# One fusion step with sampled attention on one core: scores and attention one round earlier, and another order of the last stage

**Profiler page.** How to read it: one execution, slowest core, us unless ns; L and a number is a source line. 1 busy time by engine, 2 the same in 40 slices (tenths; PEclk the granted TensorE clock), 3 DMA queues, 4 the chain that set the end, 5 groups by cost and what they waited for, 6 DMA issues and landing times.

```text
span 892.7 us, 12783 instructions
## 1 busy us (share of the span) xinstructions
PE 675.9 (76%) x3889; PEld 479.9 (54%) x3889; DVE 693.3 (78%) x1709; ACT 321.7 (36%) x828; POOL 497.6 (56%) x526
## 2 busy tenths in 40 slices
PE   5477676667777668876767777686778987899997
PEld 4366575456656646754656576465657644233322
DVE  6697977897888878788877987897888587477644
ACT  1143224224322422332233224134322365457664
POOL 4777777777777777777777777777760000000000
PEclk9587989998798989879997977899699998699999
DMA  7343343334334333433343343333330000245755
GB/s 219 91 154 105 102 152 106 103 104 151 106 106 135 119 104 106 153 105 103 101 150 105 106 153 105 102 105 106 106 100 1 1 0 1 52 104 142 174 132 149
DMA packets 32478, 96.38 MB, mean 108 GB/s; under 512 B 9788, under 2 KB 9868, under 8 KB 31176
## 3 DMA queue, kind: packets, MB, share of 16 engines
q0 software_dynamic: 24896, 67.35, 25.1%
q1 hardware_dynamic: 7344, 28.54, 11.3%
q10 hardware_dynamic: 216, 0.22, 0.1%
HBM read 93.49 MB, written 2.58 MB: 108 GB/s over the span
## 4 chain that ended last, share of the span: by engine, by line
POOL 51%; issue 18%; PE 18%; DVE 10%; ACT 1%; DMA 1%; POOLq 1%; SPq 0%; DVEq 0%; ACTq 0%
POOL gath L723 51%; PE b_v L425 3%; PE b_kv L413 3%; PE b_aux L447 2%; PE b_w L447 1%; DVE gathw L1412 1%; PE b_smp L862 1%; DMA xref<-x_ref 1%; PE b_aux L380 1%; PE b_aux L432 1%; PE b_aux L376 1%; PE b_smp L425 1%; DVE q_all L581 1%; PE b_aux L401 1%; PE b_aux L795 1%
## 5 line engine op out<-in xcount | busy, mean ns | idle before, releaser
L723 POOL DMA_INDIRECT gath<-x_pairs,row x512 | 487.8, 953 | 163.3 <-issue 155.4
L1412 DVE TENSOR_TENSOR gathw<-gath,b_w 128x512 f32<-128x512 f32 x256 | 158.7, 682 | 98.8 <-DMA gath<-x_pairs,row 98.3
L911 PE MATMUL b_smp<-w_early,gathw 128*128 128x128 f32 x1024 | 165.9, 316 | 78.9 <-DVE gathw L1412 78.9
L911 PEld LDWEIGHTS b_smp<-w_early,gathw 128*128 128x128 f32 x1024 | 133.9, 161 | 123.3 <-DVE gathw L1412 114.8
L922 PE MATMUL b_kv<-w_late,smpT 128*128 128x128 f32 x512 | 119.4, 320 | 101.4 <-DVE h_all L1315 100.7
L922 PEld LDWEIGHTS b_kv<-w_late,smpT 128*128 128x128 f32 x512 | 91.7, 224 | 119.2 <-issue 104.9
L965 ACT ACTIVATE smpT<-b_smp 128x512 f32<-128x512 f32 x64 | 38.2, 597 | 180.4 <-PE b_smp L911 180.0
L1309 DVE TENSOR_REDUCE ho<-av 128x64 f32<-128x512 f32 x66 | 64.0, 970 | 0.0
L923 PE MATMUL b_v<-w_late,smpT 128*128 128x128 f32 x256 | 60.6, 326 | 0.0
L1099 ACT ACTIVATE prob<-score 128x64 f32<-128x64 f32 x64 | 16.4, 256 | 108.1 <-DVE score L1320 106.4
L923 PE MATMUL b_kv<-w_late,smpT 128*128 128x128 f32 x256 | 54.2, 297 | 0.0
(11 more groups left out here) (371 smaller groups left out, 1233.4 us busy)
## 6 DMA issues: line engine op xcount, KB each, us to landing
gathw<-rout_out SPq DMA_DIRECT2D x54, 256.0 KB, 5.4
xref<-x_ref SPq DMA_DIRECT2D x9, 1024.0 KB, 5.8
gath<-x_pairs,row POOLq DMA_INDIRECT x512, 2.8
tokens_out<-h_all SPq DMA_DIRECT2D x9, 256.0 KB, 2.2
w_late<-late SPq DMA_DIRECT2D x1, 2089.5 KB, 12.4
w_early<-early SPq DMA_DIRECT2D x1, 424.0 KB, 3.8
rout_out<-xref ACTq DMA_DIRECT2D x9, 24.0 KB
txt_cat<-txt_table,txt_row POOLq DMA_INDIRECT x5, 6.6
```

The source lines that it names most:

```text
L723: pool.indirect_dma_start(dst, None, table, bass.IndirectOffsetOnAxis(ap=index.bitcast(U32), axis=0), engine_sem=index_used).then_inc(done ...
L911: last = pe.matmul(b_smp[:, j * 128:(j + 1) * 128], gathw[:, c % 2, k, j * 128:(j + 1) * 128], ident, is_transpose=True, start=(k == 0), s ...
L1412: dve.tensor_tensor(gathw[:, c % 2, :, j * 128:(j + 1) * 128].rearrange("p k (n c) -> p n k c", n=2), gath[:, c % RING, two, :].rearrange( ...
```

**Starting point.**

| | before |
|---|---|
| median of 3 runs | 897.38 us (891.92 to 900.24) |
| the profiled execution | 894.84 us, its span 892.7 us |
| TensorE (PE) busy | 675.9 us, 76% |
| VectorE (DVE) busy | 693.3 us, 78% |
| ScalarE (ACT) busy | 321.7 us, 36% |
| GpSimd (POOL) busy | 497.6 us, 56% |
| mean granted clock of TensorE | 0.885 |

**Computes.**

```python
# per image: 1024 queries, 8 heads, 8 points each
q_feat  = bilinear_sample(feature_map, ref)
queries = q_feat @ W_q.T
h       = gelu(layer_norm(q_feat @ W_o1 + b_o1, ln_g, ln_b))
off     = (h @ W_o2 + b_o2) * 4.0
sampled = bilinear_sample(feature_map, ref + off * scale)      # 8 points a query
keys, values = sampled @ W_k.T, sampled @ W_v.T
attn = softmax(queries . keys / sqrt(dh)) over the 8 points
h    = sum(attn * values)
# all tokens, image and text
u = layernorm(h)
h = h + _lmm(nWs, nbs, u @ Wq)     # nWs, nbs: one AdamW step on the gradients of all tokens
h = h + combined(layernorm(h))     # router, top 2 of 6 experts, each of three layers
```

**Modification.** In the image loop VectorE calls `scores_and_attention` at the end of a round, not after the weighing. It takes the scores of the round's own chunk, from keys made in this round, and the attention of the chunk before. ScalarE's exponential moves to the end of its round. The move of the queries to `qry` comes at the start of the image, a wait on `weighed` is put ahead of the copy of the weights, and one of the two drain rounds after the images falls away. In the last stage the lists of the rounds name the same work in another order; the diff shows a part of TensorE's list, and the other two are changed in the same way.

```diff
...
-                     0: ([], [("va", 5)], []),
-                     1: ([("z2", 7)], [], [("z2", 8), ("r3", 0)]),
-                     2: ([], [("lg", 2)], []),
-                     3: ([("rb", 3), ("rb", 4)], [("rb", 5), ("rh", 3)], []),
-                     5: ([("ce", 6)], [("va", 6), ("r3", 1)], []),
-                     6: ([], [("lg", 3)], [("rh", 4), ("rh", 5), ("lg", 4), ("lg", 5)]),
-                     7: ([("r3", 2), ("ce", 7)], [("va", 7)], []),
-                     8: ([], [("ce", 8)], []),
-                     9: ([], [("va", 8)], []),
-                     10: ([], [("r3", 3), ("r3", 4)], []),
-                     11: ([], [("r3", 5)], []),
...
+                     1: ([("va", 5), ("lg", 1)], [], [("z2", 7), ("r3", 0)]),
+                     2: ([], [], [("lg", 2), ("rb", 3)]),
+                     3: ([], [], [("rh", 3)]),
+                     4: ([("z2", 8), ("rb", 4)], [("lg", 3), ("rh", 4), ("r3", 1), ("rb", 5)], []),
+                     5: ([], [], [("rh", 5)]),
+                     6: ([], [], [("r3", 2), ("lg", 4)]),
+                     8: ([("lg", 5), ("ce", 6)], [("va", 6), ("ce", 7), ("ce", 8)], []),
+                     9: ([], [("va", 7), ("va", 8)], []),
+                     10: ([], [], [("r3", 3)]),
+                     11: ([("r3", 4)], [], []),
+                     12: ([("rb", 6), ("rb", 7)], [], []),
...
@@ -707,9 +709,10 @@
                                           "normed", "sg1_done", "sg2_done", "dz2_done", "dz1_done")]):
                 sp.sem_inc(s, PRIME)
 
-            for s in (keys_read, scored, exped, sem("bias_summed")):
+            for s in (keys_read, scored, exped):
+                sp.sem_inc(s, PRIME)
+            for s in (attended, sem("bias_summed")):
                 sp.sem_inc(s, PRIME - 1)
-            sp.sem_inc(attended, PRIME - 2)
             with sp.Fori(0, IMAGES) as i:
                 sp.wait_ge(ref_weighed, i * PAIRS + (PRIME + PAIRS))
                 sp.dma_start(xref[:, :, :, :, :].rearrange("p j k n c -> p (j k n c)"),
@@ -1090,27 +1093,24 @@
                                      h_all[:, bass.ds(i, 1), :].rearrange("p a n -> p (a n)"))
 
                 for r in range(CHUNKS):
+                    if r == 0:
+                        act.wait_ge(keys_read, i * CHUNKS + PRIME)
+                        act.wait_ge(read("qry"), i + (PRIME + 1))
+                        copy(qry[:, :], qry_next[:, :]).then_inc(qry_moved, 1)
                     parts(EARLIER.get(r, []))
                     act.wait_ge(summed, i * CHUNKS + (PRIME + r + 1))
                     act.wait_ge(kv_made, i * CHUNKS + (PRIME + r - 1))
                     copy(smpT[:, r % 2, :], b_smp[:, :]).then_inc(smp_copied, 1)
-                    c = (r - 1) % CHUNKS
-                    act.wait_ge(scored, i * CHUNKS + (PRIME + r))
-                    act.activation(prob[:, c % 2, :, :], score[:, c % 2, :, :], ACT.Exp, scale=DH ** -0.5
+                    parts(LATER.get(r, []))
+                    act.wait_ge(scored, i * CHUNKS + (PRIME + r + 1))
+                    act.activation(prob[:, r % 2, :, :], score[:, r % 2, :, :], ACT.Exp, scale=DH ** -0.5
                                    ).then_inc(exped, 1)
-                    if r == 0:
-
-                        act.wait_ge(read("qry"), i + (PRIME + 1))
-                        copy(qry[:, :], qry_next[:, :]).then_inc(qry_moved, 1)
-                    parts(LATER.get(r, []))
                     if r == 7:
 
                         act.activation(par("lossw"), par("lossw"), ACT.Copy, bias=MAX_ALR / C, scale=0.0
                                        ).then_inc(sem("lossw_set"), 1)
             act.sem_clear(s_act)
             chain[0] = 0
-            act.wait_ge(scored, IMAGES * CHUNKS + PRIME)
-            act.activation(prob[:, 1, :, :], score[:, 1, :, :], ACT.Exp, scale=DH ** -0.5).then_inc(exped, 1)
             last_now = lambda name: PRIME + IMAGES + 1
             mlp_part("bias_sums", None, None, None, None)
             act.wait_ge(sem("mean_done"), PRIME + IMAGES + 1)
@@ -1285,22 +1285,22 @@
 
 
 
-                c, a = (r - 1) % CHUNKS, (r - 2) % CHUNKS
+                c, a = r % CHUNKS, (r - 1) % CHUNKS
                 sc, pr = score[:, c % 2, :, :], prob[:, a % 2, :, :]
-                if r <= CHUNKS:
-                    dve.wait_ge(kv_made, base + r)
+                if r < CHUNKS:
+                    dve.wait_ge(kv_made, base + r + 1)
                     dve.tensor_tensor(qk[:, :].rearrange("p (n c) -> p n c", n=POINTS),
                                       b_k[:, :].rearrange("p (n c) -> p n c", n=POINTS),
                                       qry[:, c * C:(c + 1) * C].unsqueeze(1).broadcast_to([P, POINTS, C]), ALU.mult
                                       ).then_inc(keys_read, 1)
-                dve.wait_ge(exped, base + (r - 1))
+                dve.wait_ge(exped, base + r)
                 total = step(dve.tensor_reduce(ha[:, 1, :], pr.rearrange("p n h -> p h n"), AX, ALU.add))
                 weighed_values = step(dve.tensor_tensor(
                     av[:, :].rearrange("p (m d) -> p m d", d=DH),
                     b_v[a % 2][:, :].rearrange("p (m d) -> p m d", d=DH),
                     bc(pr.rearrange("p n h -> p (n h)"), DH), ALU.mult))
-                if r <= CHUNKS:
-                    dve.wait_ge(keys_read, base + r)
+                if r < CHUNKS:
+                    dve.wait_ge(keys_read, base + r + 1)
                     raw = step(dve.tensor_reduce(sc.rearrange("p n h -> p (n h)"),
                                                  qk[:, :].rearrange("p (m d) -> p m d", d=DH), AX, ALU.add))
                 dve.wait_ge(s_dve, total)
@@ -1419,9 +1419,6 @@
                     if r == 3:
                         points_round("gelu_arg", now, None)
                     if r == 1:
-                        dve.wait_ge(qry_moved, i + (PRIME + 1))
-                    scores_and_attention(r, i * CHUNKS + PRIME, slot(i) if r < 2 else slot(i + 1))
-                    if r == 1:
                         add_bias_sums(i + PRIME)
                         add_grads(i + (PRIME + 1))
                     if r == 0:
@@ -1437,6 +1434,7 @@
                         sync()
                         rows_live(0, now)
                     if r == 7:
+                        dve.wait_ge(weighed, i * (PAIRS * CHUNKS) + (2 * PRIME + PAIRS * CHUNKS))
                         step(dve.tensor_copy(wts[:, :, :].rearrange("p n k -> p (n k)"),
                                              wts_next[:, :, :, :].rearrange("p n a b -> p (n a b)")))
                         dve.wait_ge(issued_b, i + (PRIME + 1))
@@ -1444,10 +1442,13 @@
                         dve.wait_ge(rows_b, i + (PRIME + 2))
                         step(dve.tensor_scalar(row_base[:, :], row_base[:, :], float(H * W), None, ALU.add))
                         mlp_round(r, now, slot(i))
+                    if r == 0:
+                        dve.wait_ge(qry_moved, i + (PRIME + 1))
+                    scores_and_attention(r, i * CHUNKS + PRIME, slot(i) if r < 1 else slot(i + 1))
                 sync()
             dve.sem_clear(s_dve)
             steps[0] = 0
-            for r in range(CHUNKS, CHUNKS + 2):
+            for r in range(CHUNKS, CHUNKS + 1):
                 scores_and_attention(r, (IMAGES - 1) * CHUNKS + PRIME, h_all[:, SLOTS, :])
             dve.wait_ge(attended, IMAGES * CHUNKS + PRIME)
             last_now = lambda name: PRIME + IMAGES + 1
```

More of the change, by code:

```diff
@@ L230, in build @@
         LAST, y_last = UNITS - EPAIRS, e1_bank[:, 0:COLS]
-        PE_ROUNDS = {-1: ([("z1", 0), ("z1", 1), ("z1", 2), ("z1", 3), ("z2", 0), ("z1", 4), ("z1", 5), ("z2", 1), ("z2", 2), ("ce", 0), ("va", 0), ("z2", 3), ("ce", 1), ("z2", 4), ("z2", 5), ("ce", 2), ("va", 1), ("va", 2), ("rb", 0), ("ce", 3), ("z1", 6), ("rh", 0), ("ce", 4), ("lg", 0), ("va", 3), ("z1", 7), ("rb", 1), ("rb", 2), ("z1", 8), ("rh", 1), ("rh", 2), ("va", 4), ("lg", 1), ("ce", 5), ("z2", 6)], [], []),
-                     0: ([], [("va", 5)], []),
-                     1: ([("z2", 7)], [], [("z2", 8), ("r3", 0)]),
-                     2: ([], [("lg", 2)], []),
-                     3: ([("rb", 3), ("rb", 4)], [("rb", 5), ("rh", 3)], []),
-                     5: ([("ce", 6)], [("va", 6), ("r3", 1)], []),
-                     6: ([], [("lg", 3)], [("rh", 4), ("rh", 5), ("lg", 4), ("lg", 5)]),
-                     7: ([("r3", 2), ("ce", 7)], [("va", 7)], []),
-                     8: ([], [("ce", 8)], []),
-                     9: ([], [("va", 8)], []),
-                     10: ([], [("r3", 3), ("r3", 4)], []),
-                     11: ([], [("r3", 5)], []),
[L244 to L266, removed]
@@ L267, in build @@
```

(28 more changed lines are left out.)

**Estimate beforehand.** GpSimd's gathers bound the image phase before; after, a chain inside each round leaves no slack. Plus 8 to 24 us, minus 2 to 3 (drain) and roughly 2 (last stage), gave 908 us, range 887 to 930; slower by over 1%: 0.53.

**After the run.** Change in run time: +6.2%.

The changed kernel takes 951.99 us (949.86 to 955.42, four runs) against 897.27 us: the ratio is 1.062, with a 95% interval of 1.056 to 1.068. It is 54.7 us slower.

A forecast was written before the change was run, and what follows sets the result against it.

The forecast's parts named there:

- The gathers set the pace: Image phase: GpSimd's indirect gathers deliver a chunk of eight every 10.0 us, an image every 80 us; slack about 1.5 us a chunk.
- A chain inside the round: Image phase: scores start 5.9 us after the weighing, not 2.4; floor about 9.4 us a round, about 80.5 us for eight.
- the sum of the forecast: Image phase, eight images: no slack left and a permanent excess the ring of four chunks can't absorb, plus 8 to 24 us.
- The clock costs 1 to 3 us an image: Image phase: granted clock 0.885 on average with TensorE now in the chain, estimated at another 1 to 3 us an image.
- The drain is 2 to 3 us shorter: Drain after the images: one shorter drain, minus 2 to 3 us.
- The new order of the last stage gives 2 us: Last stage: new order, with TensorE nearly always busy after 790 us, roughly minus 2 us.
- The rival: Image phase rounds just keep up, excess zero; drain and last stage give 5 to 8 us: 890 us; no separate chance given.

**Why the forecast had the direction and missed the size.**

The main cause of the measured 54.7 us: the change turned each round of the image phase into a chain of engines that wait for one another, and TensorE, left without work for 2.5 to 4.4 us ahead of the sum over corners in six rounds of eight, ran those sums at or near half clock (mean granted clock 0.50 to 0.57). A turn of eight rounds takes 88.8 us instead of the 80 us in which the gathers deliver. With matmuls whose result is not used (a filler) put into TensorE's gaps, and nothing else changed, the clock stayed at 1.00, the turn took 80.8 us, and the kernel 892.0 us instead of 952.0. Of the 69.9 us by which the image phase got longer, 61.6 went with the clock and 8.3 are the chain's at full clock; a shorter drain gave back 2.5 us and the new order of the last stage 9.9 us (together 57.5 us between the two profiled executions).

- **The gathers set the pace, with about 1.5 us of slack a chunk: right.** Before, the weighing waited 98.8 us for gathered rows. After, it waits for none.
- **A chain inside the round with a floor of 9.4 us, and 80.5 us for eight rounds at full clock: right.** With the clock held up by filler a turn takes 80.8 us, the shortest rounds 9.4 and 9.5 us. The image phase then ends 8.3 us later than before, 1.0 us an image; the sum of the forecast (plus 8 to 24 us, which is the clock's 1 to 3 us an image) counted nothing for that.
- **The clock costs 1 to 3 us an image: this is the step that failed.** It cost 61.6 / 8 = 7.7 us. The forecast had only the mean clock of the kernel before (0.885) to go by, and read the length of the sum from a round in which it ran at 1.00. But the change itself makes the idle time after which the clock falls, and makes it ahead of the sum over corners, which is now in the chain. In rounds 0 to 5 of every image the sum ran at 0.50 to 0.57 and took 3.4 to 3.7 us instead of 2.45; in the other two, with 0.1 to 0.2 and 1.8 us of idle time ahead of it, it ran at 1.00. In two rounds of the six the keys and values, or part of the transposes ahead of them, ran at half clock as well, and these took 12.4 and 12.7 us. The kernel before had slow stretches too (16 of 64 sums and 18 of 64 chunks of keys and values under a mean clock of 0.70), but there the gathers set the pace: with the new order of the last stage it took 883.7 us, and with the same filler besides 887.1. The page "TensorE: Matmul & The Clock Gate" of the Trainium skill, section "HAM oscillation — how this bites in real kernels", tells of a loop whose waits let the clock drop anew in each turn, so that each turn starts cold. The trace agrees for the six rounds, with 0.50 to 0.57 behind the wait, though the wait here is one for VectorE and not for a DMA.
- **The drain is 2 to 3 us shorter: right,** 2.5 us from the last weighing to the parameter update.
- **The new order of the last stage gives 2 us: too small.** It gives 10 us: with the new lists alone the kernel took 883.7 us against 893.8. It closes a stretch, 40 to 60 us after the parameter update, in which VectorE was busy for 5.8 of 20 us and TensorE's clock was 0.60. The forecast argued from the part of the stage after 790 us, where TensorE is nearly always busy, and this stretch lies ahead of it.
- **The rival, that the rounds just keep up with the gathers and the kernel takes 890 us, did not come.** The filled kernel comes near that time (892.0 us), but by luck: its rounds don't quite keep up (8.3 us late), and the last stage gives back 10 us where 2 were forecast. The rival's own sum was off as well: a drain of 2 to 3 us and a last stage of 2 us give 4 to 5 us, not 5 to 8.

Not every part is settled. That the clock stays up when TensorE is given work is shown by the filler; how short the gaps would have to be was not tried, and the gap ahead of a sum doesn't tell all: in the kernel before one sum ran at 1.00 behind 2.7 us of idle time, another at 0.50 behind 1.0 us. That the attention's new place costs by itself is shown too: with the place changed and the old keys kept, the kernel took 931.3 us against 893.8. Two things in it are not told apart. TensorE, in order, waited up to 8.8 us for the attention ahead of its keys and held back other work behind them, and behind that wait the keys and values ran slow in 32 of 64 chunks. In the changed kernel this wait is gone, since the keys wait for no attention of their own round.

**What to carry to other kernels.**

Before a software stage is taken out of a loop, write down the chain that then stands inside one turn, and compare it with the turn's period, engine by engine: here a slack of 1.5 us a turn was gone when the scores had to start 5.9 us after the weighing and not 2.4. Then mark where TensorE will be idle in that chain, and as a caution cost what comes right behind such a gap at half clock, not at the mean clock of the profile; here that was so in six rounds of eight. Where such a gap can't be avoided and TensorE lies in the chain, filler matmuls can give it back (60 us here); where another engine sets the pace they gave nothing (887.1 us with, 883.7 without).

**What the runs showed of the hardware.**

TensorE's granted clock can go down and up once in a round of 10 us, in step with the program: idle for 4.2 us, 0.54 over the next 3.5 us, 1.00 over the 2.1 us of keys and values. In the changed kernel it did so in the same rounds of each of the eight images. A mean clock that moves only from 0.885 to 0.854 for the whole kernel hid a loss of about 60 us. It fell on the sums (48 slow ones of 64, 16 before), which were in the chain, while slow keys and values became fewer (8 of 64, 18 before). 464 additional matmul calls (928 records; 235 us of busy time for all 1,030 in that group) made the kernel 60 us faster.
